# Perceiver layer on eight cores: turned context chunks, projections piece by piece, int32 ternary weights, softmax in two halves

### What does this kernel compute?

```python
# L0_xattn_ref: x (16, 64, 512) and ctx_768 (16, 1601, 384); one head of width 512
q = layernorm(layernorm(x)) @ Wq + bq
k = layernorm(ctx) @ Wk + bk;  v = layernorm(ctx) @ Wv + bv
x = x + softmax(q @ k.T * 512 ** -0.5) @ v @ Wo + bo

# L0_attn_ref: 64 tokens, 16 heads of width 32, relative positions
y = layernorm(x); q, k, v = heads(y @ Wq + bq), heads(y @ Wk + bk), heads(y @ Wv + bv)
s = clip(q @ k.T / sqrt(32), -1e5, 1e5) + einsum('bhid,ijd->bhij', q, rel_pos)
a = softmax(s); a = a / (a.sum(-1) + 1e-8)
x = x + (a @ v) @ Wo + bo

# L0_ffn_ref: W1 (2048, 512), W2 (512, 2048)
def ternary(w):
    scale = maximum(mean(abs(w)), 1e-8)
    return clip(round(w / scale), -1, 1)
x = x + gelu(layernorm(x) @ ternary(W1).T + b1) @ ternary(W2).T + b2
```

### Which lines change?

- Chunks 1, 2 and the tail of the context are loaded a second time, already transposed by the host (`ctxT1` to `ctxT3`); only the eight tiles of chunk 0 are turned on TensorE. The row-major context is still loaded whole.
- The two first projections take their weights in pieces of 128 rows, each with a semaphore; the vector constants are loaded ahead of them.
- A key's reciprocal deviation is widened by VectorE to 128 columns and spread by one transpose a tile, instead of two matmuls a tile.
- W1 is issued ahead of the other attention weights, W2 behind the stores of the relative scores.
- Ternary: multiply into int32, clip to [-1, 1] in a second pass; ScalarE does the multiply for the first quarter of W2 alone. W2's magnitudes are all ScalarE's, its scale is known behind the third layer norm.
- The attention softmax is one subtract, one Exp and one sum for each half, on both halves.
- The two residual additions on GpSimd start when the layer norm is done.

```diff
+            def turned_context(ch):
+
+                for c in range(KC):
+                    sp.dma_start(xT[ch][:, c], A[f"ctxT{ch}"][:, c]).then_inc(xT_loaded[ch][c], 16)
...
-            weight(xwq, "xWq", "xwq_loaded")
             sp.dma_start(vec[:, :], A["vec"]).then_inc(s["vec_loaded"], 16)
-            weight(xwkT, "xWkT", "xwk_loaded")
-            for g in GROUPS:
+            for c in range(KD):
+                sp.dma_start(xwq[:, c, :], A["xWq"][c * P:(c + 1) * P, :]).then_inc(xwq_loaded[c], 16)
+            for c in range(KE):
+                sp.dma_start(xwkT[:, c, :], A["xWkT"][c * P:(c + 1) * P, :]).then_inc(xwk_loaded[c], 16)
+            for g in GROUPS[:NG - 3]:
                 context(g)
+            turned_context(1)
+            context(NG - 1)
+            turned_context(NCH - 1)
+            for g in GROUPS[NG - 2:]:
+                context(g)
+            turned_context(NCH - 2)
             sp.dma_start(xbo[:, :], A["xbo"].partition_broadcast(P)).then_inc(s["bo_loaded"], 16)
             weight(xwv[:, :, :], "xWv", "xwv_loaded")
             weight(xwo[:, :, :], "xWo", "xwo_loaded")
             weight(awq[:, :, :], "aWq", "awq_loaded")
+            for i in range(4):
+                sp.wait_ge(s["chunk_scored"], (1, 2, 2, NCH)[i])
+                src = A["W1T"].rearrange("(c p) f -> p c f", p=P)[:, :, i * (F // 4):(i + 1) * (F // 4)]
+                sp.dma_start(w1raw[i], src).then_inc(w1_loaded[i], 16)
             sp.dma_start(relT[:, :], A["relT"]).then_inc(s["rel_loaded"], 16)
             weight(awk[:, :, :], "aWk", "awk_loaded")
             weight(awv[:, :, :], "aWv", "awv_loaded")
+            weight(awo[:, :, :], "aWo", "awo_loaded")
...
-            for i in range(4):
-                if i in (0, 3):
-                    sp.wait_ge(s["chunk_scored"], NCH if i else NCH - 2)
-                src = A["W1T"].rearrange("(c p) f -> p c f", p=P)[:, :, i * (F // 4):(i + 1) * (F // 4)]
-                sp.dma_start(w1raw[i], src).then_inc(w1_loaded[i], 16)
-
-            sp.wait_ge(s["weighted"], NCH)
-            for i in range(4):
-                src = A["W2T"].rearrange("(c p) f -> p c f", p=P)[:, i * (KF // 4):(i + 1) * (KF // 4), :]
-                sp.dma_start(w2raw[i], src).then_inc(w2_loaded[i], 16)
-            weight(awo[:, :, :], "aWo", "awo_loaded")
+            def second_weight(i, parts):
+
+                for q in parts:
+                    at = i * (KF // 4) + q
+                    src = A["W2T"].rearrange("(c p) f -> p c f", p=P)[:, at:at + 2, :]
+                    sp.dma_start(w2raw[i][:, q:q + 2, :], src).then_inc(w2_loaded[i], 16)
...
+            sp.wait_ge(s["weighted"], NCH)
+            second_weight(0, (0,))
...
                 sp.dma_start(rsk[:, sl, :], src).then_inc(skew_loaded[half], 16)
+            second_weight(0, (2,))
+            for i in range(1, 4):
+                second_weight(i, (0, 2))
...
-            pool.wait_ge(s["x1_ready"], 2)
+            pool.wait_ge(s["ln_done"], 3)
...
-            pool.wait_ge(s["x2_ready"], 2)
+            pool.wait_ge(s["ln_done"], 5)
...
-            def signs(i):
+            def rounds(i, h):
 
                 act.wait_ge(s["thr_ready"], i // 4 + 1)
-                if i >= NSGN:
-                    act.wait_ge(s["ternary_done"], 2 * (i - NSGN + 1))
-                act.activation(sgn[i % NSGN], (w1raw + w2raw)[i].rearrange("p a b -> p (a b)"), ACT.Sign, bias=thr[:, i // 4:i // 4 + 1],
-                               scale=1.0).then_inc(s["sign_done"], 1)
-
+                sl = slice(2 * h, 2 * h + 2)
+                act.activation(wint[i][:, sl, :], (w1raw + w2raw)[i][:, sl, :], ACT.Identity, bias=0.0,
+                               scale=winv[:, i // 4:i // 4 + 1]).then_inc(s["round_done"], 1)
...
-            signs(1)
-            signs(2)
-            signs(3)
-
-            act.wait_ge(s["row_negmax"], 1)
-            for hp in range(HP):
-                act.activation(psb[:, hp, :], ssb[:, hp, :], ACT.Exp, bias=rows16[:, 2, hp:hp + 1], scale=1.0,
-                               accum_out=rows16[:, 1, hp:hp + 1]).then_inc(s["row_exp"], 1)
-            act.wait_ge(s["row_sub"], 1)
-            act.activation(psb[:, HP:2 * HP, :], ssb[:, HP:2 * HP, :], ACT.Exp, bias=0.0, scale=1.0).then_inc(s["row_exp"], 1)
+            magnitudes(4)
+            magnitudes(5, (0,))
+
+            for half in range(2):
+                act.wait_ge(s["row_sub"], half + 1)
+                act.activation(psb[:, half * HP:(half + 1) * HP, :], ssb[:, half * HP:(half + 1) * HP, :], ACT.Exp, bias=0.0,
+                               scale=1.0).then_inc(s["row_exp"], 1)
...
+            magnitudes(5, (1,))
+            magnitudes(6, (0,))
...
+            magnitudes(6, (1,))
+            magnitudes(7)
...
+            rounds(4, 0)
+            rounds(4, 1)
...
+            def project_by_source(dsts, w, kk, src, loaded, done, final=None):
...
+                for c in range(kk):
+                    pe.wait_ge(loaded[c], 16)
+                    if final is not None and c == kk - 1:
+                        pe.wait_ge(s[final], 1)
+                    for m, (bank, at) in enumerate(dsts):
+                        ins = pe.matmul(bank[:, at:at + P], w[:, c, m * P:(m + 1) * P], src[:, c, :],
+                                        start=(c == 0 and first[id(bank)] == m), stop=(c == kk - 1 and last[id(bank)] == m))
...
             def scores(n, c):
...
-                pe.wait_ge(s["key_taken"], max(i for i, (j, u) in enumerate(TILES) if j in tiles_in(ch)) + 1)
+                if ch in xT_loaded:
+                    pe.wait_ge(xT_loaded[ch][c], 16)
+                else:
+                    pe.wait_ge(s["key_taken"], 2 * CH * (ch + 1))
...
             def spread_rstd(n):
...
-                        ins = pe.matmul(u_ps[u * L:(u + 1) * L, at:at + m], krs[0:m, j // 2, x:x + 1].to_broadcast([m, L]), ident_f[0:m, 0:m],
-                                        start=True, stop=True)
+                    ins = pe.transpose((u_ps, hbank[0])[n // (NCH - 1)][:, at:at + m], spread_krs(j)[0:m, :], ident_f[0:m, 0:m])
...
-            turn_keys(3, 9)
+            turn_keys(1, 7)
             pe.wait_ge(s["a_centred"], 1)
-            scores(0, 0)
-            turn_keys(12, 2)
-            scores(0, 1)
-            turn_keys(14, 2)
-            scores(0, 2)
-            turn_keys(16, 1)
+            for c in range(KC):
+                scores(0, c)
             spread_rstd(0)
-            turn_keys(17, 2)
-            scores(1, 0)
-            turn_keys(19, 2)
-            scores(1, 1)
-            turn_keys(21, 1)
 
             pe.wait_ge(s["a0_taken"], KC)
             for e in range(KE):
...
-            scores(3, 0)
-            spread_rstd(3)
-            scores(3, 1)
             turn_probs(0)
-            scores(3, 2)
             turn_probs(1)
-
+            pe.wait_ge(s["rstd_copied"], NCH - 1)
+            weighted(0)
+            spread_rstd(NCH - 1)
+            for c in range(KC):
+                scores(NCH - 1, c)
+            weighted(1)
+            turn_probs(2)
+            weighted(2)
+            turn_probs(3)
             pe.wait_ge(s["rstd_copied"], NCH)
-            for n in range(NCH):
-                weighted(n)
-                if n + 2 < NCH:
-                    turn_probs(n + 2)
+            weighted(3)
...
+            pe.wait_ge(s["clipped"], 2)
+            keep_warm(u_ps, 12)
...
-            keep_warm(tb[0], 1)
+            spread_sums(1)
...
+            def widen_rstd(n):
...
+                    x = 2 * (j % 2)
+                    dve.tensor_copy(spread_krs(j)[0:m, :].rearrange("p (u q) -> p u q", u=2),
+                                    krs[0:m, g, x:x + 2].unsqueeze(2).to_broadcast([m, 2, L])).then_inc(s["key_widened"], 1)
...
+                dve.reciprocal(winv[:, w:w + 1], wscale[:, w:w + 1]).then_inc(s["thr_ready"], 1)
...
+            def ternary(i, h, act_rounds=False):
+
+                dve.wait_ge(s["thr_ready"], i // 4 + 1)
                 dst = w1t[:, :, i * (F // 4):(i + 1) * (F // 4)] if i < 4 else w2t[:, (i - 4) * (KF // 4):(i - 3) * (KF // 4), :]
-                src = (w1raw + w2raw)[i]
-                for h in halves:
-                    sl = slice(2 * h, 2 * h + 2)
-                    dve.scalar_tensor_tensor(out=dst[:, sl, :], in0=src[:, sl, :], scalar=thr[:, i // 4:i // 4 + 1],
-                                             in1=sgn[i % NSGN].rearrange("p (a b) -> p a b", a=4)[:, sl, :], op0=ALU.is_gt,
-                                             op1=ALU.min).then_inc(s["ternary_done"], 1)
+                sl = slice(2 * h, 2 * h + 2)
+                if act_rounds:
+                    by_act[0] += 1
+                    dve.wait_ge(s["round_done"], by_act[0])
+                else:
+                    whole[0] += 1
+                    dve.tensor_scalar(wint[i][:, sl, :], (w1raw + w2raw)[i][:, sl, :], winv[:, i // 4:i // 4 + 1], None,
```

(131 more changed lines are left out.)

87 lines of the change are left out of this document (26 added, 61 removed).

### What does the profiler show before the change?

How to read it: one execution, slowest core, us unless ns; L and a number is a source line. 1 busy time by engine, 2 the same in 40 slices (tenths; PEclk the granted TensorE clock), 3 DMA queues, 4 the chain that set the end, 5 groups by cost and what they waited for, 6 DMA issues and landing times.

```text
span 131.9 us, 2596 instructions; the slowest of 8 cores (126.5 to 131.9 us)
## 1 busy us (share of the span) xinstructions
PE 108.6 (82%) x1052; PEld 85.3 (65%) x1052; DVE 74.3 (56%) x173; ACT 69.6 (53%) x148; POOL 12.9 (10%) x20
## 2 busy tenths in 40 slices
PE   5984898999999999999943997950796990899991
PEld 5984797545776344499832995940546780899980
DVE  0402175999906461532272371806499697999932
ACT  4002318665426520014977729999457994759600
POOL 2100020534160000000050000000000005000000
PEclk9999999999999999999999559995599999679999
DMA  3999999999999987999999997323430000000002
GB/s 80 86 331 311 276 343 344 284 155 242 332 278 259 338 207 158 225 302 293 299 306 344 345 360 297 71 80 107 108 80 0 0 5 2 0 0 5 0 0 80
DMA packets 15535, 24.17 MB, mean 183 GB/s; under 512 B 2850, under 2 KB 7204, under 8 KB 15524
## 3 DMA queue, kind: packets, MB, share of 16 engines
q1 hardware_dynamic: 15524, 24.02, 63.8%
HBM read 22.97 MB, written 1.05 MB: 182 GB/s over the span
## 4 chain that ended last, share of the span: by engine, by line
issue 54%; PE 25%; DMA 7%; DVE 5%; POOL 3%; ACT 2%; SPq 1%; POOLq 0%; DVEq 0%; ACTq 0%
DMA vec<-in_vec 7%; PE s_ps L800 7%; PE s_ps L503 5%; PE t_ps L531 4%; PE s_ps L809 3%; PE t_ps L809 3%; PE s_ps L539 2%; DVE kst L860 1%; DVE y L840 1%; POOL xbo L324 1%; POOL abo L330 1%; PE t_ps L554 1%; POOL krs L318 1%; ACT xt_area L351 1%; PE t_ps L570 1%
## 5 line engine op out<-in xcount | busy, mean ns | idle before, releaser
L513 PE MATMUL t_ps<-ones_f,ident_f 128*128 128x128 f32 x90 | 14.8, 322 | 1.5 <-POOL ident_f L304 1.5
L513 PEld LDWEIGHTS t_ps<-ones_f,ident_f 128*128 128x128 f32 x90 | 13.7, 233 | 1.7 <-POOL ident_f L304 1.5
L351 ACT COPY xt_area<-t_ps 128x384 f32<-128x384 f32 (+1 forms) x26 | 10.9, 477 | 5.7 <-PE t_ps L531 5.6
L860 DVE BATCH_NORM_STATS2 kst<-raw_area 128x6 f32<-128x384 f32 (+1 forms) x26 | 12.6, 545 | 0.5 <-DMA raw_area<-in_ctx 0.5
L531 PEld LDWEIGHTS t_ps<-ident_f,raw_area 128*128 128x128 f32 (+1 forms) x78 | 8.2, 141 | 5.6 <-issue 5.3
L531 PE MATMUL t_ps<-ident_f,raw_area 128*128 128x128 f32 (+1 forms) x78 | 10.9, 276 | 0.4 <-ACT xt_area L351 0.3
L910 DVE SCALAR_TENSOR_TENSOR w1t<-xt_area,small,pb_area 128x1024 f16<-128x1024 f32 x6 | 7.4, 1280 | 5.6 <-ACT pb_area L415 5.6
L539 PE MATMUL s_ps<-xt_area,a_sb 128*64 128x512 f32 (+1 forms) x48 | 10.1, 516 | 0.2 <-ACT xt_area L351 0.2
L407 ACT ACTIVATE junk<-xt_area 128x1024 f16<-128x1024 f32 x8 | 8.4, 1055 | 3.3 <-DMA xt_area<-in_W1T 3.2
L800 PE MATMUL s_ps<-awv,w1t 128*128 128x128 f16 x128 | 8.9, 243 | 0.3 <-ACT awv L476 0.3
L318 POOL TENSOR_TENSOR krs<-kve,minus_half 128x4 f32<-128x4 f32 (+1 forms) x7 | 6.8, 965 | 24.7 <-DVE kve L866 24.7
(11 more groups left out here) (171 smaller groups left out, 198.6 us busy)
## 6 DMA issues: line engine op xcount, KB each, us to landing
raw_area<-in_ctx SPq DMA_DIRECT2D x12, 384.0 KB, 11.6
xt_area<-in_W1T SPq DMA_DIRECT2D x4, 1024.0 KB, 20.6
raw_area<-in_W2T SPq DMA_DIRECT2D x4, 1024.0 KB, 16.5
wk_area<-in_xWq SPq DMA_DIRECT2D x1, 1024.0 KB, 9.3
xwo<-in_xWo SPq DMA_DIRECT2D x1, 1024.0 KB, 17.0
awq<-in_aWq SPq DMA_DIRECT2D x1, 1024.0 KB, 19.1
awk<-in_aWk SPq DMA_DIRECT2D x1, 1024.0 KB, 18.5
awv<-in_aWv SPq DMA_DIRECT2D x1, 1024.0 KB, 18.5
```

The lines of the kernel that those rows point to most:

```text
L351: act.copy(xT[j // CH][:, u, :, at:at + m], tb[i % 3][:, 0:KC * P].rearrange("p (c k) -> p c k", c=KC)[:, :, 0:m]).then_inc(s["key_taken"], 1)
L513: pe.matmul(bank[:, 0:P], ident_f[:, :], ones_f[:, :], start=True, stop=True)
L860: dve.bn_stats(kst[0:m, g, k, :], raw[0:m, u, j, 0:DC]).then_inc(s["key_stats"], 1)
```

### How long did it take before?

| | |
|---|---|
| time, three runs | 133.06 us median (131.27 to 133.72) |
| the profiled execution | 133.59 us, span of its slowest core 131.9 us |
| busy | PE 82%, DVE 56%, ACT 53%, POOL 10% |
| DMA | 24.17 MB, 183 GB/s over the span |

### What was expected?

The prediction took the DMA, no longer TensorE, as the limit up to the query projection. From 133 us it took 9 (query projection), 2.5 (attention) and 1 (layer norm), added 1 (W2's ternary): 121.5 us, range 116.5 to 127.

### Faster or slower?

The kernel now needs 7.8% more time.

| | us |
|---|---|
| before, median of 5 runs | 133.06 (131.27 to 142.59) |
| changed, median of 5 runs | 143.73 (142.1 to 144.83) |
| ratio changed to before | 1.078 (95% interval 1.0714 to 1.0846) |
| span of the slowest core in the profiled execution, before / changed | 131.9 / 141.4 |

The kernel is 7.8% slower.

What follows compares the result with a forecast made beforehand.

Steps and rivals of the forecast that it cites:

- The transposes of the keys bound the context stage: Context stage: 78 key transposes take 10.9 us of TensorE; removing 54 saves about 7.5 us of it.
- The stage then hangs on the DMA: Context stage: 10.3 MB queued lands near 38 us; the last weighted sum ends near 47 us instead of 56.
- The additional 3.35 MB: Context loads: the change adds 3.35 MB, after which the context stage hangs on the DMA.
- W1 lands near 62 us, the query projection starts at 64.5.: Before self-attention: W1, last of 17.5 MB, then two 1.06 us magnitude passes; query projection 9 us earlier than 73.6.
- In attention no W2 load stands in front of the skewed scores, 2.5 us gained.: Self-attention: no W2 load ahead of the skewed scores and no Sign passes on ScalarE, together 2.5 us gained.
- 1 us from the layer norm's scaling: Layer norm: scaling two halves took 1.67 us beside GpSimd's addition; running alone should gain 1 us.
- 1 us lost to W2's ternary at the end: Kernel's end: W2's ternary comes later, with two passes a half instead of one of 1.27 us; 1 us lost.
- The rival: Feed-forward and W1: slow ternary passes add 8 to 10 us of VectorE, W1 no earlier; about 136 us; slower 0.03.

### Why was the prediction wrong?

The main cause of the slowdown is the changed context stage. With it alone put back as before, on cores with a granted clock above 0.92, the last weighted sum ended at 53.2 us instead of 60.8 and the span fell from 139.6 to 131.7 us (medians over cores). The loss lies between the first and the last weighted sum, 17.6 us instead of 10.0: the last chunk's scores, softmax and sum stand there, and TensorE runs in part at its lower clock. The second cause is that W2 comes late in front of a softmax that stands behind W2's magnitude passes: with W2's issue moved early as well, the span fell to 126.2 us, and the kernel took 0.996 of the time of before (interval 0.980 to 1.011), so no difference from it is shown. The forecast was 121.5 us with a range of 116.5 to 127 and a chance of 0.92 of being faster; the kernel took 143.73.

- **"The transposes of the keys bound the context stage; 54 of 78 go, 7.5 us of TensorE."** The work went, even more of it (21.56 us busy between 22 and 44 us became 11.76), and gave almost nothing: the first weighted sum began at 43.1 us instead of 44.8, though the folded query came 2.6 us earlier. VectorE was busy 16.1 of these 22 us before and 17.0 after, and its stream got longer: the key statistics ended at 39.6 us instead of 34.7 (33.1 with the stage put back), as the scaling of three chunks instead of one and the widening now stand among them. The wrong step was the one from TensorE's share to the stage's length.
- **"The stage then hangs on the DMA and the turned pieces land near 38 us; one score piece, the softmax and a 2.8 us sum follow, the last sum ends near 47 us."** This is the step that failed most: it ended at 60.8 us. The landing was about right (the last turned piece landed at 40.1 us, median), but 20.7 us followed it, not 9. VectorE runs in order, and the first weighted sum had to wait for its multiply behind the last group's statistics (ended at 39.6 us) and a widening; it began at 43.1. Then TensorE did four weighted sums and the last chunk's scores in a fixed order, 17.6 us against 10.0 before. On the slowest core TensorE stood idle for 2.8 us ahead of the first sum, with the last turned piece landed (40.7 us), and did its scores only behind that sum. With the scores moved ahead of the first sum that stretch was 11.1 us, yet it began 4.8 us later. The sum counted only what follows the last piece, and took everything else as done.
- **What the bytes cost.** The additional 3.35 MB were taken as the limit of the stage. Without these loads (their places filled with ones), every instruction of TensorE, VectorE and ScalarE kept, the way from the folded query to the last weighted sum was 42.7 us instead of 45.5; with the whole stage put back 38.1. So at most 2.8 us are the bytes, and 4.6 us the order and the clock.
- **The clock was left out.** The kernel before kept TensorE busy and at 2.4 GHz (granted 1.00) from 22 to 67 us. The changed one idled in waits, and the grant was 0.69 between 38 and 52 us, so partly 1.2 GHz. On the slowest core the sums that take 2.81 us at the full clock took 4.21 and 4.50. Added matmuls brought the clock back and 3.1 us of this stretch with it, though they lost more elsewhere. That an idle TensorE falls to 1.2 GHz is also what the Trainium skill says ("TensorE: Matmul & The Clock Gate", Part 1), and the trace agrees: 1.00 in the full stage, 0.69 in the one with holes.
- **"W1 lands near 62 us, the query projection starts at 64.5."** W1 landed at 65.0 us (67.7 before), so this part was about right, but the projection started at 75.5 and did not wait for it. In the kernel before it began 15.9 to 18.6 us after the last weighted sum, in the changed one 14.6 us on all 8 cores; with the context stage put back W1 landed at 53.7 us, and the projection again started 14.6 us after the last sum, at 67.9. The limit was the work behind the last weighted sum, not the DMA.
- **"In attention no W2 load stands in front of the skewed scores, 2.5 us gained."** From the query projection to the first exponential it took 29.4 us instead of 22.8. Up to the addition of the skewed scores nothing was gained (20.9 us instead of 21.2): before, W2's last piece had landed at 81.0 us, about when the first store was issued (79.9), so there was little in front to take away. From that issue to the first skewed load's it took 8.7 us, against 8.8 before, and the load itself landed after 6.4 us instead of 4.6, with W2's first piece now issued ahead of it. Then SyncE held seven of W2's eight pieces until both stores had landed, while ScalarE's passes over them stood ahead of the exponentials. With the passes moved behind the exponentials these began at 98.0 us instead of 104.6. The edit's order was in the diff, and the prediction did read that W2 came later; it charged this to the end of the kernel (1 us) and not to the softmax.
- **"1 us from the layer norm's scaling, 1 us lost to W2's ternary at the end."** Both held about. The scaling took 0.74 us for two halves, where it had taken 1.67 beside GpSimd's addition, and the way from the first hidden matmul to the end grew by 1.4 us.
- **The rival** (two ternary passes as slow as the old one, W1 no earlier; 136 us) had the right side by the wrong mechanism: the passes over W2 take 0.75 and 0.69 us each, not 1.27, and W1 landed 2.7 us earlier.

The rows for the last two points: the changed kernel's page, part 5, with the multiply over W1, whose mean holds one pass of 1.47 us beside GpSimd's addition, and the clip over W2; and from its timeline one multiply over W2 and the layer norm's scaling:

```profile
L938 DVE TENSOR_SCALAR xt_area<-xt_area,small 128x1024 int32<-128x1024 f32 x8 | 6.7, 836 | 0.0
...
L941 DVE TENSOR_SCALAR xt_area<-raw_area 128x1024 f16<-128x1024 int32 x8 | 5.6, 694 | 1.8 <-ACT raw_area L434 1.6
```

```profile
73.56 0.74 DVE L853 TENSOR_SCALAR y<-x,small 128x256 f32<-128x256 f32 x2 [0.67 <-POOL small L335]
...
125.66 0.74 DVE L938 TENSOR_SCALAR raw_area<-raw_area,small 128x1024 int32<-128x1024 f32 x1
```

How the loss between the first and the last weighted sum divides exactly stays open. With the clock brought back the stretch was 14.5 us, so 3.1 of its 7.6 us go with the clock, and the other 4.5 remain with the order; but no run changed both, and moving the last chunk's scores alone brought the last sum's end forward by only 1.8 us, as the first sum then began later. The same change with the turned loads kept and VectorE's order mended was not tried.

### What carries over to other kernels?

An engine that is 98% busy bounds a stage only as long as no other is close behind: before its work is taken away, lay the next engine's in-order stream, with its waits, beside it, and ask what still stands behind the last transfer. Holes in TensorE cost twice, as here the work after them also ran at the lower clock (sums of 2.81 us took up to 4.50). A pass over data that comes late must not stand ahead of the critical path on an in-order engine; write down for every stream what each entry waits for, and on the DMA's issuing queue too.

### What did the runs show of the hardware?

- An addition on GpSimd and a one-input pass on VectorE did not run side by side. The layer norm's scaling of two halves took 1.67 us beside the addition and 0.74 us with it moved behind; VectorE's widening copies took 1.42 us for two behind and beside GpSimd's addition, against 0.35; one multiply into int32, which the moved addition now met, took 1.47 us against 0.74; and one subtraction of 0.55 us took 6.05 us beside nine fills of GpSimd. The Trainium skill ("SBUF — State Buffer", Who interferes with whom) says that VectorE in its two-port modes and GpSimd share a pair of ports as an exclusive lock, held for the whole instruction; the traces agree, and the last case shows that the wait can last over several of GpSimd's instructions.
- A multiply from f32 to int32 took 0.74 us for 1,024 columns where it ran undisturbed and the clip from int32 to f16 0.69 us, while the old two-input pass took 1.27 us. Two passes cost 1.43 us instead of 1.27, and ScalarE's Sign pass (2.0 us for 2,048 columns) falls away.
- The second of the two stores of the relative scores, 384 KB each, took up 9.3 us of the chain, with the queue otherwise holding one 512 KB piece of W2: the page shows 31 to 184 GB/s in these slices.
